# A graph-attention layer: the last norm's offset laid into the result in advance, the row scatters adding to it

**Trace summary.** The page is one execution under the profiler, slowest core; times in us unless marked ns, Lnnn a source line. Parts: engine busy times, 40 slices in busy tenths (PEclk is TensorE's granted clock), DMA queues, the critical chain, the costliest instruction groups (busy, mean ns, idle before and its releaser), DMA issues.

```text
span 668.5 us, 8453 instructions
## 1 busy us (share of the span) xinstructions
PE 514.9 (77%) x2354; PEld 392.1 (59%) x2354; DVE 479.5 (72%) x1150; ACT 319.3 (48%) x673; POOL 367.1 (55%) x389
## 2 busy tenths in 40 slices
PE   2999998805554379885969688999997777999990
PEld 1656655603332267673757567777785565787880
DVE  7565647638798977999949998998863899950112
ACT  1433443415554346765682432555653543646541
POOL 6411221157734548863772288888787888621113
PEclk9999999858767688896997888999999787999996
DMA  7999999999999647876891045445652353300001
GB/s 237 374 406 417 409 412 414 397 401 358 411 409 383 257 147 252 314 272 217 324 244 53 13 125 174 124 132 152 183 163 66 117 161 107 102 17 17 17 18 48
DMA packets 49137, 147.78 MB, mean 221 GB/s; under 512 B 13055, under 2 KB 24077, under 8 KB 40897
## 3 DMA queue, kind: packets, MB, share of 16 engines
q0 software_dynamic: 23792, 71.94, 31.8%
q1 hardware_dynamic: 25296, 75.26, 29.9%
HBM read 141.32 MB, written 20.97 MB: 243 GB/s over the span
## 4 chain that ended last, share of the span: by engine, by line
DVE 39%; PE 33%; DMA 11%; issue 8%; ACT 4%; POOL 2%; POOLq 0%; SPq 0%; DVEq 0%; ACTq 0%
PE bank L1246 10%; PE bank L1232 7%; DVE score L946 5%; DVE ring L945 5%; DVE ring L965 5%; DMA adj_i_sb<-in_adj 5%; DVE ring L969 4%; PE bank L1123 4%; DMA ring<-in_xT 4%; PE bank L1141 3%; PE bank L1211 2%; PE bank L1171 2%; DVE ring L765 2%; PE bank L1125 2%; POOL ring L531 2%
## 5 line engine op out<-in xcount | busy, mean ns | idle before, releaser
L531 POOL DMA_INDIRECT ring<-rec_scratch,rec x172 | 220.8, 1284 | 52.6 <-issue 52.6
L592 ACT ACTIVATE adj_b_sb<-adj_i_sb 128x2048 bf16<-128x2048 int32 x64 | 121.9, 1907 | 94.7 <-DMA adj_i_sb<-in_adj 93.6
L1232 PE MATMUL bank<-h1T,w_sb 128*128 128x256 f32 x512 | 127.5, 402 | 15.6 <-ACT uT L666 15.6
L1246 PE MATMUL bank<-w_sb,uT 128*128 128x256 f32 x512 | 121.7, 393 | 3.5 <-ACT uT L666 3.4
L1232 PEld LDWEIGHTS bank<-h1T,w_sb 128*128 128x128 f32 x512 | 101.7, 203 | 34.5 <-issue 20.0
L1246 PEld LDWEIGHTS bank<-w_sb,uT 128*128 128x128 f32 x512 | 98.3, 197 | 19.4 <-ACT uT L666 6.3
L1141 PE MATMUL bank<-adj_b_sb,bit_diag 128*128 128x256 bf16 x512 | 77.1, 313 | 25.6 <-DVE adj_b_sb L781 20.8
L666 ACT ACTIVATE uT<-bank,cols 128x256 f32<-128x256 f32 x128 | 58.0, 475 | 72.8 <-PE bank L1232 72.8
L1141 PEld LDWEIGHTS bank<-adj_b_sb,bit_diag 128*128 128x128 bf16 x512 | 56.4, 112 | 43.0 <-issue 23.6
L1123 PE MATMUL bank<-early,ring 128*128 128x512 f32 x128 | 64.2, 626 | 15.6 <-DMA early<-in_bv 12.1
L945 DVE TENSOR_TENSOR ring<-ring 128x1280 f32<-128x1280 f32 (+6 forms) x32 | 59.3, 1854 | 10.7 <-DMA ring<-rec_scratch,rec 10.7
(11 more groups left out here) (145 smaller groups left out, 707.3 us busy)
## 6 DMA issues: line engine op xcount, KB each, us to landing
adj_i_sb<-in_adj SPq DMA_DIRECT2D x64, 1024.0 KB, 9.7
rec_scratch<-y_sb POOLq DMA_DIRECT2D x12, 384.0 KB, 7.2
ring<-in_xT SPq DMA_DIRECT2D x32, 128.0 KB, 12.3
rec_scratch<-uT POOLq DMA_DIRECT2D x10, 384.0 KB, 8.0
rec_scratch<-ring POOLq DMA_DIRECT2D x10, 384.0 KB, 7.3
ring<-rec_scratch,rec POOLq DMA_INDIRECT x204, 5.4
rec_scratch<-in_x POOLq DMA_DIRECT2D x8, 384.0 KB, 9.3
w_sb<-in_w1T SPq DMA_DIRECT2D x1, 1024.0 KB, 12.3
```

The lines of the kernel that those rows point to most:

```text
L531: pool.indirect_dma_start(ring[:, u + 2 + i, :], None, kv_rows, bass.IndirectOffsetOnAxis(rec[:, s, i:i + 1], 0), bounds_check=2 * N - 1, ...
L592: nc.scalar.activation(adj_b_sb[:, i % BB, :], adj_i_sb[:, i % AB, :], ACT.Square, accum_out=row_sum[:, t, half:half + 1]).then_inc(adj_ca ...
L1232: ins = nc.tensor.matmul(ff1_ps_at(u, f), w1_sb[:, k, f * P:(f + 1) * P], h1T[:, k, :], start=k == 0, stop=k == KD - 1)
L1246: nc.tensor.matmul(ff2_bank(u, i)[:, 0:D], uT[:, f, i * P:(i + 1) * P], w2_sb[:, f, :], start=f == 0, stop=False)
```

**Starting point.**

| What | Before |
|---|---|
| median time | 668.65 us |
| the profiled execution: its time, its span | 670.2 us, 668.5 us |
| busy: TensorE, VectorE, ScalarE, GpSimd | 514.9, 479.5, 319.3, 367.1 us |
| chain that ended last, by engine | DVE 39%, PE 33%, DMA 11%, issue 8%, ACT 4%, POOL 2% |
| scatters to the result (`out_h`) | 32, their DMA lands after 2.4/2.5/4.6 us (least, median, most) |
| loads of half a row tile of the matrix | 64 of 1024 KB, median 9.7 us from issue to landing |
| load of the diagonal, the last on SyncE's queue | one of 16 KB, landing after 8.6 us |

**Task.**

```python
q, k, v = (h @ W.T + b, in 8 heads of 32, for Wq, Wk, Wv)
scores = jnp.where(mask == 0, -1e9, q @ k.T / sqrt(32))
ctx = softmax(scores) @ v
h1 = _layer_norm(h + ctx @ Wo.T + bo, ln1_g, ln1_b)
ff = relu(h1 @ W1.T + b1) @ W2.T + b2
h2 = _layer_norm(h1 + ff, ln2_g, ln2_b)      # (y - mean) * rsqrt(var + 1e-5) * ln2_g + ln2_b
```

**Change tried.** SyncE, after the last of its loads, writes the offset into all 32 tiles of `out`: 32 stores of 128 KB, each from the broadcast tile `be2_sb`. VectorE's addition is gone, so a tile is ready to be scattered after the multiplication. The scatter adds its rows in DRAM to what is there, and waits, the first one in effect, until all 32 stores have landed. The scatter's flag for indices out of bounds changes too.

```diff
+            sp.wait_ge(layers_in, LAYERS_IN)
+            for t in range(T):
+                sp.dma_start(out[t * P:(t + 1) * P, :], be2_sb[:, :]).then_inc(out_begun, 16)
...
             def scatter(u, k):
                 n = u * UNIT + k
                 pool.wait_ge(out_ready, n + 1)
+                pool.wait_ge(out_begun, 16 * T)
                 pool.indirect_dma_start(out, bass.IndirectOffsetOnAxis(rec[:, sorted_at[n], S:S + 1], 0), y_sb[:, u % YB, k, :],
-                                        None, bounds_check=N - 1, oob_is_err=False).then_inc(y_out[u % YB * UNIT + k], 16)
+                                        None, bounds_check=N - 1, oob_is_err=True, compute_op=ALU.add)\
+                    .then_inc(y_out[u % YB * UNIT + k], 16)
...
                 dve.wait_ge(normed[1], n + 1)
-                nc.vector.tensor_tensor(y, y, g2_sb[:, :], ALU.mult).then_inc(gained, 1)
-                dve.wait_ge(gained, n + 1)
-                nc.vector.tensor_tensor(y, y, be2_sb[:, :], ALU.add).then_inc(out_ready, 1)
+                nc.vector.tensor_tensor(y, y, g2_sb[:, :], ALU.mult).then_inc(out_ready, 1)
```

More of the change, by code:

```diff
@@ L294, in graph_attention_kernel @@
         y_ready = sem("y_ready")
-        gained = sem("gained")
+        out_begun = sem("out_begun")
         out_ready = sem("out_ready")
```

**Forecast.** From 355 us on no single engine was taken to bound the kernel: VectorE, TensorE and partly GpSimd lead by turns. VectorE's 4 us and 0.4 us at the end off, 1 us landing on: net about -3, 665.5 us, likely 661 to 675.

**Effect.** The kernel needs nearly the same time, 0.5% more.

The changed kernel takes 672.50 us (672.1 to 672.9), beside 668.52 us for the kernel before: ratio 1.005, 95% interval 1.003 to 1.0071. It is slower by 0.5%, about 4 us; the forecast was 665.5 us. The profiled execution took 672.35 us with a span of 670.6 us.

A forecast was written before the change was run, and what follows sets the result against it.

The forecast's parts named there:

- The scatter's cost on GpSimd: GpSimd's time per scatter, taken as unchanged at the 0.98 us of a plain one; no term in the sum.
- the landing of the last scatter: At the kernel's end, adding reads and writes DRAM; 1 us more expected on the exposed landing of 2.5 us.
- the strongest way to the other side: Adding scatter costs GpSimd 1 us more each, some 12 gathers' turns slip, about 677 us; slower by over 1% had 0.20.
- GpSimd's slack: GpSimd busy for 54 of 65 us; there, scatters 1 us longer would make some 12 gathers' turns slip.
- VectorE's saving: 12 additions on the chain, four until 403 us, eight from 476 to 565 us: 5.5 us at most, 4 us taken.
- idle time: Where TensorE leads, between VectorE's stretches and from 565 to 652 us, VectorE's saved time was to gain nothing.
- The stores and the wait: First scatter slips from 355.7 us by 13 to 27 us into 22.3 us of GpSimd idle; at worst a few microseconds.
- The end: At the kernel's end, one addition of 0.4 us comes off and the last scatter's landing takes 1 us more.
- the extra read in DRAM: Adding in DRAM means a read and a write where there was a write; landing expected 1 us longer.

**Why the prediction was wrong.**

The change made the kernel 4.0 us slower (668.5 to 672.5 us), where the forecast was 3 us faster: inside the range of 661 to 675 us, but on the other side of the starting time. **The main cause is that a scatter which adds in DRAM occupies GpSimd for 1.62 us instead of 1.04 us, and GpSimd is full, without a gap over 0.5 us, from about 382 to 566 us and has its last scatters in a row at the end.** With the plain scatter put back into the changed kernel, all else left, the time was 663.0 us: the adding costs 9.5 us and eats the 5.9 us that the rest of the change earns. With plain scatters and GpSimd kept busy for about as long by a power whose result nothing reads, the time was 675.7 us.

- **The scatter's cost on GpSimd: the step that failed.** The sum took it as unchanged, without giving a reason, and charged the adding only 1 us, for the landing of the last scatter. A longer instruction was named as the strongest way to the other side, priced at 1 us for each scatter and 677 us in all; it came, with 0.58 us, which at 13 scatters would have made 665.5 + 7.5 = 673 us of it. In the middle of the kernel 13 scatters start between 420 and 565 us, 13 x 0.58 = 7.5 us, and 7.7 us arrived on VectorE's side. That these agree so closely is partly luck: counted on GpSimd itself, the scatters and roots between its roots at 378 and 566 us took 6.9 us more.
- **GpSimd's slack.** The prediction quoted GpSimd as busy for 54 of 65 us, and let a longer scatter come through there in full; that reading was right. The gaps of 0.2 to 0.3 us before each indirect DMA fill the rest, so there is no room. VectorE's wait for the reciprocal root of the norm, a GpSimd operation that stands behind scatters and gathers in program order, went from 18.9 to 29.1 us between 385 and 565 us, and the gathers' share of the chain of waits between 440 and 500 us from 8 to 24%.
- **VectorE's saving.** Estimated at 4 us, 5.5 at most, from 12 additions on the chain of waits. The chain of the kernel before shows nine until 565 us, three until 403 us and six from 494 us on, so the count was misread; and the chain doesn't bound the gain either. With the addition alone taken out the kernel took 662.2 us, 6.6 us less. In the traces 12 of the 17 tiles from 335 to 570 us each come 0.40 to 0.50 us sooner after the one before, some of them where TensorE leads the chain and the saving was held to be idle time; the 17 together save 6.3 us. VectorE itself was busy there for 86.2 of the 93 us from 385 to 478 us: the chain of waits names one path and doesn't show how little slack another has. With the adding scatter in place, the same removal, stores included, is worth only 674.0 - 672.5 = 1.5 us, since VectorE then waits for GpSimd's root: 20.1 us with the addition, 29.1 without. The parts don't add: +5.1 us for the adding scatter alone, -6.6 for the addition and +0.8 for the stores make -0.7, and +4.0 was measured.
- **The stores and the wait.** The prediction had the first scatter slip by 13 to 27 us into 22.3 us of GpSimd's idle time. It slipped by 7.4 us, the idle time took it, and stores and wait together cost 0.8 us, within the noise. The mechanism was right, the stores were quicker than sized: the scatter behind them started at 363.1 us, 20 us after the diagonal's load had landed (343.0 us), where 24 to 40 us had been reckoned for 4 MB.
- **The end.** Forecast: 0.4 us off for the last addition and 1 us more for the landing. The addition gave nothing there: with it alone taken out, the end from the last eviction on took 16.7 us, beside 16.5 before. In the trace of the changed kernel the last scatter starts 10.0 us after the last eviction instead of 7.6, because the scatters in a row each take 0.57 us more; the median landing went from 2.5 to 3.9 us. From that eviction to the end it is 1.8 us longer, less than these together, since what follows the last scatter's record is shorter (6.8 instead of 8.0 us); why, no run shows. Nor does a run show the extra read in DRAM that the forecast gave as the reason for a later landing: HBM reads are 141.32 MB in both profiles.

**What to carry to other kernels.**

Moving an operation from an engine into a DMA moves cost to whoever issues the DMA: price the new form of the instruction on the issuing engine, and where that engine runs without a pause assume that all of it comes through. Whether an engine is full is read from the starts of its instructions, the gaps put down to issue counted in, not from its busy time. And parts of a change that act on two engines that lead by turns must not be summed: the slower one takes back what the other gains.

**What the runs showed of the hardware.**

**An adding scatter goes out in smaller pieces.** In the last stretch, from 655 us on, the five plain scatters of the kernel before moved 0.66 MB in 240 packets, 80 of them under 512 B: 160 for data, 32 to a scatter, of 4 KB each. The adding ones took 640 data packets, one for each row of 1 KB. The queue's lines of the kernel before:

```profile
DMA packets 240, 0.66 MB, mean 39 GB/s; under 512 B 80, under 2 KB 80, under 8 KB 240
q0 software_dynamic: 240, 0.66, 10.8%
```

The changed kernel, same stretch:

```profile
DMA packets 722, 0.67 MB, mean 40 GB/s; under 512 B 80, under 2 KB 720, under 8 KB 720
q0 software_dynamic: 720, 0.66, 33.9%
```

That the finer packets are what GpSimd spends its 0.58 us on is a guess that no run tests. The Trainium skill, DMA: Bandwidth & Descriptors, § Anatomy of one DMA, calls descriptor generation small and says that many descriptors can be emitted before the cost shows. If the guess holds, the measurement decides otherwise here: 128 rows take 1.04 us of GpSimd in one form and 1.62 us in the other, and both are on the path.

**VectorE's operations with two inputs in SBUF seem to hold GpSimd.** The kernel before, all engines, VectorE's and GpSimd's lines around a long multiplication:

```profile
527.89 4.68 DVE L945 TENSOR_TENSOR ring<-ring 128x4352 f32<-128x4352 f32 x1
528.28 5.18 POOL L531 DMA_INDIRECT ring<-rec_scratch,rec  x1 [0.30 <-issue]
532.61 4.69 DVE L946 TENSOR_REDUCE score<-ring 128x136 f32<-128x4352 f32 x1
533.76 0.99 POOL L531 DMA_INDIRECT ring<-rec_scratch,rec  x1 [0.30 <-issue]
```

The gather that starts inside the multiplication lasts 5.18 us and ends 0.9 us after it; the next one, inside a reduction just as long but with one input, takes 0.99 us. The rest of the trace agrees: between 380 and 566 us, 36 of GpSimd's instructions take over 0.12 us longer than usual, 42 us longer together, and every one ends 0.84 to 0.94 us behind a VectorE operation on two tensors. The Trainium skill, SBUF — State Buffer, § SBUF: two separate sides, states that a VectorE operation with two SBUF inputs locks out a GpSimd operation that reads SBUF; this trace agrees, as far as a gather counts as one (it reads its row list `rec`).

The addition that the change removes has two such inputs, but this explains little of the 6.6 us: only three of the 36 end behind it, some 0.6 us longer together. That GpSimd got through the same list in 181.6 instead of 185.3 us without the addition is measured; why, no run isolates.
